# One program for the third mixture's choice, and a loop in TensorE's part of the second mixture

**Profiler page.** How to read it: one execution, slowest core, us unless ns; L and a number is a source line. 1 busy time by engine, 2 the same in 40 slices (tenths; PEclk the granted TensorE clock), 3 DMA queues, 4 the chain that set the end, 5 groups by cost and what they waited for, 6 DMA issues and landing times. The chain is left out here.

```text
span 2269.6 us, 36516 instructions
## 1 busy us (share of the span) xinstructions
PE 1670.2 (74%) x11025; PEld 1179.1 (52%) x11025; DVE 919.2 (40%) x2442; ACT 717.1 (32%) x1792; POOL 595.1 (26%) x717
## 2 busy tenths in 40 slices
PE   3699997185798638997349457877887668977693
PEld 2355554032365338997226344776873224646682
DVE  1156663656254431221857564322551312642000
ACT  0345553023554303443021201222223234640151
POOL 0000000001010171222810077732734710211324
PEclk8789997596855758999559658998998878555596
DMA  1390000240000217775100013999992100000382
GB/s 39 98 276 1 2 1 10 81 134 1 5 2 1 63 29 202 228 227 149 43 11 1 8 43 91 345 322 287 342 323 66 45 11 1 2 1 9 107 263 73
DMA packets 252807, 223.73 MB, mean 99 GB/s; under 512 B 26179, under 2 KB 230693, under 8 KB 252568
## 3 DMA queue, kind: packets, MB, share of 16 engines
q1 hardware_dynamic: 184242, 149.49, 22.1%
q0 software_dynamic: 19712, 40.01, 5.6%
q10 hardware_dynamic: 48704, 32.38, 4.6%
HBM read 165.26 MB, written 57.44 MB: 98 GB/s over the span
## 5 line engine op out<-in xcount | busy, mean ns | idle before, releaser
L3112 PE MATMUL moe2x_bank<-moe2x_xT,moe2x_w 128*128 128x128 f32 x1056 | 140.2, 289 | 45.3 <-issue 42.9
L2978 POOL DMA_INDIRECT slots_in<-moe2x_xtok,moe2x_slot x144 | 150.1, 1042 | 84.0 <-issue 84.0
L3112 PEld LDWEIGHTS moe2x_bank<-moe2x_xT,moe2x_w 128*128 128x128 f32 x1056 | 129.5, 200 | 54.5 <-issue 40.2
L1820 PE MATMUL expert_y_ps<-expert_w,expert_hid 128*90 128x128 f32 x1024 | 123.5, 274 | 0.0
L1852 ACT ACTIVATE expert_hid<-expert_hid_ps,moe_b1T 128x180 f32<-128x180 f32 x256 | 84.2, 411 | 121.7 <-PE expert_hid_ps L1808 121.7
L1820 PEld LDWEIGHTS expert_y_ps<-expert_w,expert_hid 128*90 128x90 f32 x1024 | 114.4, 160 | 0.1
L3335 DVE COPY moe2x_xT<-moe2x_bank 128x512 f32<-128x512 f32 x66 | 45.6, 691 | 159.9 <-PE moe2x_bank L3100 159.7
L567 POOL TENSOR_TENSOR h<-h,lstm_h1T 128x64 f32<-128x64 f32 x45 | 20.9, 465 | 338.3 <-DVE lstm_h1T L543 338.3
L282 ACT ACT_TABLE_LOAD x12 | 15.4, 1283 | 287.6 <-PEq L80 287.6
L2988 POOL DMA_INDIRECT moe_got<-slots_out,moe_slot_back x72 | 77.6, 1078 | 91.0 <-DMA slots_out<-moe2x_y 69.3
L2836 POOL DMA_INDIRECT moe_got<-slots_out,moe_slot_back x72 | 77.5, 1077 | 83.2 <-SPq L60 61.6
(11 more groups left out here) (568 smaller groups left out, 3851.7 us busy)
## 6 DMA issues: line engine op xcount, KB each, us to landing
moe2x_w<-in_L_ffn_W SPq DMA_DIRECT2D x198, 192.0 KB
expert_w<-in_L_ffn_w SPq DMA_DIRECT2D x128, 256.0 KB
slots_in<-zeros SPq DMA_DIRECT2D x1, 16896.0 KB, 61.8
moe2x_rows<-slots_in SPq DMA_DIRECT2D x66, 256.0 KB, 5.4
slots_out<-moe2x_y ACTq DMA_DIRECT2D x66, 256.0 KB, 5.2
moe2x_w<-in_L_ffn_W ACTq DMA_DIRECT2D x66, 192.0 KB, 5.2
sink_gates<-gate_rows SPq DMA_DIRECT2D x6, 1920.0 KB, 8.2
experts_w<-in_L_ffn_W SPq DMA_DIRECT2D x16, 514.0 KB
```

Of the source, the lines that this page charges most:

```text
L1820: mm = pe.matmul(out, hid[p][:, f, s * HC:(s + 1) * HC], w2[g][:, f, :], start=(f == 0), stop=(f == HID - 1))
L2978: pool.indirect_dma_start(out=slots_in, out_offset=bass.IndirectOffsetOnAxis(ap=slot[:, j, t:t + 1], axis=0), in_=xtok[:, j, :], in_offset ...
L3112: mm = pe.matmul(up_ps[p][f][:, b * P:(b + 1) * P], w[r][:, b, f * P:(f + 1) * P], xT[p][:, b * P:(b + 1) * P], start=True, stop=True)
```

**Old kernel.**

| | before |
|---|---|
| median of 3 runs | 2268.26 us |
| lowest, highest | 2264.14, 2271.6 us |
| the profiled execution | 2271.12 us |
| its span | 2269.6 us |
| its mean granted TensorE clock | 0.779 of full speed |
| TensorE matmuls busy | 1670.2 us (74%) |
| VectorE busy | 919.2 us (40%) |
| ScalarE busy | 717.1 us (32%) |
| GpSimd busy | 595.1 us (26%) |

**Computes.**

```python
# second mixture: 64 experts, 6 per token, and two shared experts
logits = x @ Wr
probs = softmax(logits); top_w, top_i = top_k(probs, 6); top_w /= sum(top_w)
routed = sum over e of swiglu(x, Wg[e], Wu[e], Wd[e]) * gate[:, e]
out = shared + routed + x

# third mixture: 8 experts, 1 per token; the gate of a single choice is 1
router_logits = xf @ Wr + br
topk_logits, topk_idx = top_k(router_logits, 1)
topk_gates = softmax(topk_logits)
oe = relu(xf @ W1[e] + b1[e]) @ W2[e] + b2[e]      # for the token's expert e
out = where(topk_idx == e, topk_gates * oe, 0)
```

**Patch.**

`choose_experts` and `dispatch` give way to one program, `place_single`, in which TensorE and ScalarE work on chunks written out, with two buffers; VectorE handles all 24 tiles in one go; the sums over the tiles ahead come from five doubling steps (`STEPS` is 1, 2, 4, 8, 16) on VectorE; and the positions of all 24 tiles come from three products into one bank. ScalarE, not VectorE, copies the turned token rows to `xtok`. In `swiglu_moe` TensorE's groups 0 to 9 are written out, 10 to 29 are a loop with a body of ten groups that runs twice, and 30 to 65 are written out. In the loop the numbers that waits compare with come from registers.

```diff
-def choose_experts(nc, k, name, Wr, br, s):
+def place_single(nc, k, name, Wr, br, s, slots_in):
...
+    STEPS = [1 << n for n in range(NTT.bit_length()) if 1 << n < NTT]
...
+        summed = run[len(STEPS) % 2]
         @block.gpsimd
...
             pool.drain().then_inc(const_ready, 1)
+            pool.wait_ge(slots_ready, 2)
+            for j in range(NTT):
+                if j % QT == 0:
+                    pool.wait_ge(x_ready, j // QT + 2)
+                pool.indirect_dma_start(out=slots_in, out_offset=bass.IndirectOffsetOnAxis(ap=s.slot[:, j, 0:1], axis=0),
+                                        in_=s.xtok[:, j, :], in_offset=None, bounds_check=s.blocks * P - 1,
+                                        oob_is_err=False).then_inc(stored, 16)
+            pool.wait_ge(stored, 16 * NTT)
 
         @block.tensor
         def _(pe):
             pe.wait_ge(const_ready, 2)
...
+            def logits(i):
+                if i >= 2:
+                    pe.wait_ge(lt_ready, i)
+                pe.matmul(lt_ps[i % 2][:, 0:LC], wr[:], k.n[:, ts(i, LC)], start=True, stop=True).then_inc(lt_done, 1)
+
+            def turn(i):
+                if i >= 2:
+                    pe.wait_ge(x_ready, i)
+                for q in range(QT):
+                    mm = pe.transpose(x_ps[i % 2][:, q, :], k.n[:, i * LC + q * TT:i * LC + (q + 1) * TT], k.ident[:])
+                mm.then_inc(x_turned, 1)
+
+            logits(0)
+            for i in range(NLC):
+                if i + 1 < NLC:
+                    logits(i + 1)
                 pe.wait_ge(lt_ready, i + 2)
                 for q in range(QT):
...
+                    mm = pe.transpose(lg_ps[:, QT * i + q, :], lt[i % 2][:, q * TT:(q + 1) * TT], k.ident[0:E, 0:E])
+            mm.then_inc(lg_done, 1)
+            for i in range(2):
+                turn(i)
+            pe.wait_ge(counted, 2)
+            pe.matmul(small_ps[:, 0:E], k.ones[0:TT, 0:TT], summed[:, NTT - 1, :], start=True, stop=True).then_inc(totalled, 1)
             pe.wait_ge(taken_ready, 2)
...
+            pe.transpose(small_ps[0:E, 0:TT], taken[:], k.ident[0:TT, 0:TT]).then_inc(taken_turned, 1)
+            cols = cum_ps[:, 0:NTT * E]
+            pe.matmul(cols, s.lower[:], s.both[:].rearrange("p j e -> p (j e)"), start=True, stop=False, skip_group_check=True)
+            pe.matmul(cum_ps[:, E:NTT * E], k.ones[0:TT, 0:TT], summed[:, 0:NTT - 1, :].rearrange("p j e -> p (j e)"), start=False,
+                      stop=False, skip_group_check=True)
             pe.wait_ge(takenT_ready, 2)
...
+            pe.matmul(small_ps[:, 0:E], takenT[:], s.lower[0:E, 0:E], start=True, stop=True).then_inc(first_done, 1)
+            pe.wait_ge(first_ready, 2)
+            pe.matmul(cols.rearrange("p (j e) -> p j e", e=E), k.ident[0:TT, 0:TT],
+                      s.first[:].unsqueeze(1).to_broadcast([TT, NTT, E]), start=False, stop=True, skip_group_check=True).then_inc(cum_done, 1)
+            for i in range(2, NLC):
+                turn(i)
...
         @block.scalar
         def _(act):
...
+            for i in range(NLC):
                 act.wait_ge(lt_done, i + 2)
...
+                act.activation(lt[i % 2][:], lt_ps[i % 2][:, 0:LC], ACT.Identity, bias=bias[:, 0:1]).then_inc(lt_ready, 1)
+            act.wait_ge(lg_done, 2)
+            act.copy(lg[:], lg_ps[:]).then_inc(lg_ready, 1)
+            for i in range(NLC):
+                act.wait_ge(x_turned, i + 2)
+                act.copy(s.xtok[:, ts(i, QT), :], x_ps[i % 2][:]).then_inc(x_ready, 1)
 
         @block.vector
         def _(dve):
             dve.wait_ge(const_ready, 2)
...
+            dve.wait_ge(lg_ready, 2)
+            for j in range(NTT):
+                dve.max(best[:, j, :], lg[:, j, :])
+            dve.drain()
+            for j in range(NTT):
+                dve.max_index(besti[:, j, :], best[:, j, :], lg[:, j, :])
+            dve.drain()
+            dve.tensor_copy(bestf[:], besti[:, :, 0])
+            dve.drain()
+            dve.tensor_tensor(s.both[:], s.iota[:].unsqueeze(1).to_broadcast([TT, NTT, E]),
+                              bestf[:].unsqueeze(2).to_broadcast([TT, NTT, E]), ALU.is_equal)
+            dve.drain()
+            dve.tensor_copy(run[0][:], s.both[:])
+            dve.drain()
+            for n, step in enumerate(STEPS):
+                old, new = run[n % 2], run[(n + 1) % 2]
+                dve.tensor_copy(new[:, 0:step, :], old[:, 0:step, :])
+                dve.tensor_tensor(new[:, step:NTT, :], old[:, step:NTT, :], old[:, 0:NTT - step, :], ALU.add)
+                dve.drain()
+            dve.drain().then_inc(counted, 1)
...
+            dve.wait_ge(cum_done, 2)
+            dve.tensor_tensor(at[:], cum_ps[:, 0:NTT * E].rearrange("p (j e) -> p j e", e=E), s.both[:], ALU.mult)
+            dve.drain()
+            dve.tensor_reduce(slot_f[:], at[:], AX_X, ALU.add)
+            dve.drain()
+            dve.tensor_copy(s.slot[:, :, 0], slot_f[:])
+            dve.drain().then_inc(slots_ready, 1)
...
-def dispatch(nc, k, name, s, slots_in, shared=None):
...
@@ swiglu_moe, tensor
-            def turn(n):
-                r = n % RING
-                pe.wait_ge(rows_in[r], 16 * (n // RING) + 17)
-                if n >= 1:
+            def early(n, before):
+                return isinstance(n, int) and n < before
+
+            def turn(n, r, ring):
+                pe.wait_ge(rows_in[r], 16 * ring + 17)
+                if not early(n, 1):
                     pe.wait_ge(xT_ready, n + 1)
...
+            def body(n, at, ring):
+                r = at % RING
+                up(n, at % 2, r, ring + at // RING)
+                if not (isinstance(n, int) and n == ALL - 1):
+                    turn(n + 1, (r + 1) % RING, ring + (at + 1) // RING)
+                if not early(n, 1):
+                    down(n - 1, (at - 1) % 2, (at - 1) % RING)
...
-            turn(0)
-            for n in range(ALL):
-                up(n)
-                if n + 1 < ALL:
-                    turn(n + 1)
-                if n >= 1:
-                    down(n - 1)
-                    for j in mixes_behind(n - 1):
-                        turn_back(j)
-            down(ALL - 1)
+            ROUND = 2 * RING
+            ROUNDS = len(groups(0)) // ROUND
+            turn(0, 0, 0)
+            for n in range(ROUND):
+                body(n, n, 0)
+            with pe.Fori(1, ROUNDS) as i:
+                for at in range(ROUND):
+                    body(ROUND * i + at, at, 2 * i)
+            for n in range(ROUND * ROUNDS, ALL):
+                body(n, n, 0)
+                for j in mixes_behind(n - 1):
+                    turn_back(j)
+            down(ALL - 1, (ALL - 1) % 2, (ALL - 1) % RING)
...
-        yield from choose_experts(nc, k, "route3", Wr, br, s)
-        dispatch(nc, k, "dispatch3", s, slots_in)
+        yield from place_single(nc, k, "place3", Wr, br, s, slots_in)
```

More of the change, by code:

```diff
@@ L2226, in __init__ @@
         self.table = c.sb("table", [1, self.blocks], I32)
-def choose_experts(nc, k, name, Wr, br, s):
-    E, TOP, soft = s.E, s.TOP, br is None
+def place_single(nc, k, name, Wr, br, s, slots_in):
+    E = s.E
     spans = -(-s.blocks // TT)
+    STEPS = [1 << n for n in range(NTT.bit_length()) if 1 << n < NTT]
     with Core(nc, name) as c:
         wr, bias = c.sb("wr", [P, E]), c.sb("bias", [E, 1])
[L2238 to L2247, removed]
+        iota_i, fill_i, number_i = c.sb("iota_i", [TT, E], I32), c.sb("fill_i", [TT, MOST_BLOCKS], I32), c.sb("number_i", [TT, spans], I32)
+        fill, number = c.sb("fill", [TT, MOST_BLOCKS]), c.sb("number", [TT, spans])
+        yield [(wr[:], Wr), (bias[:], br.rearrange("(e o) -> e o", o=1))]
+        lt = [c.sb(f"lt{p}", [E, LC]) for p in range(2)]
+        lg = c.sb("lg", [TT, NTT, E])
+        best, besti = c.sb("best", [TT, NTT, 8]), c.sb("besti", [TT, NTT, 8], U32)
+        bestf = c.sb("bestf", [TT, NTT])
+        run = [c.sb(f"run{p}", [TT, NTT, E]) for p in range(2)]
         count = c.sb("count", [TT, E])
@@ L2251, in choose_experts @@
         passed_end, owner = c.sb("passed_end", [TT, spans, E]), c.sb("owner", [TT, spans])
[L2252 to L2259, removed]
+        at, slot_f = c.sb("at", [TT, NTT, E]), c.sb("slot_f", [TT, NTT])
+        lt_ps, lg_ps = [c.ps(f"lt_ps{p}", [E, BANK]) for p in range(2)], c.ps("lg_ps", [TT, NTT, E])
+        x_ps = [c.ps(f"x_ps{p}", [TT, QT, P]) for p in range(2)]
+        cum_ps, small_ps = c.ps("cum_ps", [TT, BANK]), c.ps("small_ps", [TT, BANK])
+        stored = c.pool_dma_sem("stored")
+        const_ready, lt_done, lt_ready, lg_done, lg_ready, x_turned, x_ready, counted, totalled = (
+            c.sem(n) for n in ("const_ready", "lt_done", "lt_ready", "lg_done", "lg_ready", "x_turned", "x_ready", "counted", "totalled"))
+        taken_ready, taken_turned, takenT_ready, first_done, first_ready, cum_done, slots_ready, owner_ready, owner_turned = (
```

(162 more changed lines are left out.)

**Predicted.** It took the chain to GpSimd's scatters as the third mixture's bound and DMA transfers as the second's. An earlier first scatter (17 us) and unpaused scatters (17) sum to 34, the loop 0: 2234 us, range 2223 to 2246.

**After the run.** New time over old: 0.9835, so faster.

| | before | with the change |
|---|---|---|
| median | 2266.26 us (4 runs) | 2229.94 us (4 runs) |
| lowest, highest | 2264.14, 2271.6 us | 2223.83, 2234.8 us |
| span of the profiled execution | 2269.6 us | 2226.3 us |
| its mean granted TensorE clock | 0.779 | 0.791 |

The ratio is 0.9835, with a 95% interval of 0.9803 to 0.9867: 30 to 45 us less. Runs of one kernel differ by some 7 to 11 us here, so the medians place the gain less sharply than the timelines do.

The account below looks back on a forecast made before the run.

Parts of the forecast that it names:

- The scatters without pauses: Third mixture's dispatch: 24 scatters at a pitch of 1.30 us last 31 us instead of 48, gaining 17 us.
- The first scatter: Third mixture's choice and dispatch: GpSimd's first scatter starts near 2064 instead of 2081, 17 us earlier.
- logits and turns: Third mixture's choice, TensorE: six logits of 1.76 us and six turns of about half a microsecond end by about 2046.
- starts, positions and slots: Third mixture, between the count near 2058 and the first scatter near 2064: about 6 us more.
- a little earlier: Third mixture's choice: logits and turns end somewhat before about 2046 if TensorE's clock rises; no size given.
- 48 products becoming one: Third mixture's count: products that held the count back until 2064.46 become one, so the count comes near 2058.
- The loop: Second mixture's first half: shorter TensorE code relieves little, jumps and register waits cost little; 0 to 5 us either way, likeliest 0.
- The strongest way to a slower kernel: Second mixture: register waits cost 2.7 us in each of twenty looped groups, 54 us; kernel about 2288 us; chance of slower 0.04.

**Why the prediction was right, and where it was short.**

The forecast was 2234 us, 34 less than before, with a range of 2223 to 2246; 2229.94 was measured, 36.3 less than before by the medians. The mechanism held; one of its two terms was too small. The timelines show 40.9 us gained where 34 were forecast; that the total came out closer than that lies within the spread of the runs, and is luck.

**The main cause** is the new program in the third mixture. With it alone, and TensorE's second-mixture groups written out as before, the kernel took 2228.19 us against 2270.06 (ratio 0.9809, interval 0.9775 to 0.9844). The stage from GpSimd's first instruction to the experts' first product shrank by 40.9 us in the trace, from 106.4 to 65.5, and by just as much without the loop.

**The scatters without pauses: forecast 17 us, measured 17.3.** The forecast read a pitch of 1.30 us off the scatters within a chunk and held that 24 of them would run at that pitch once they no longer waited for VectorE chunk by chunk. They do: 30.03 us from the first to the last, against 47.32. VectorE was only the last link of that wait: it had itself waited 37.3 us for TensorE's 18 products per chunk. That these were the brake is shown by the run in which 18 such products per chunk were put back ahead of the turns of the token rows: with all slots written just as early, the pauses returned, and the stage grew by 13.0 us. What the pitch consists of did not change, 0.99 us of GpSimd and 0.30 between two. The Trainium skill ("DMA: Bandwidth & Descriptors", section "SWDGE vs HWDGE vs iDMA") says that a core of GpSimd computes the descriptors of its transfers in software. The trace agrees as far as it goes: each scatter kept GpSimd busy for 0.99 us, whether its slots had been ready long before or just then.

**The first scatter: forecast 17 us earlier, measured 23.6.** This is the term that was mis-sized, and 6.6 of the 6.9 us by which the stage gained more than forecast. From the first logits the forecast gave 13.6 us to logits and turns, 12 to VectorE up to the count, and 6 to starts, positions and slots. Measured were 9.1, 9.8 and 6.6, counted from the first logits to the first scatter. Two causes:

- The forecast costed one chunk's logits (one product, a pair of matmul records) at 1.76 us, as in the rows of before, where the granted clock was 0.50 (1.2 GHz) through the whole choice; it named the rise of the clock only as "a little earlier". With a chunk ahead, TensorE starts with two such pairs back to back, toward their end the clock rises to its upper level (2.4 GHz), and a pair takes 0.97 us; so it was in all three traces with the chunk ahead. With the chunk ahead taken out and everything else left, TensorE paused 0.74 us per chunk, the clock stayed at 0.50, a pair took 1.77 us, and the first scatter came 9.0 us later. That is the lookahead and the clock together: by the two traces 4.1 us less idle time and 4.9 us less busy time. The forecast had counted on the first, since its 13.6 us hold no pauses; the second is its miss of 4.5 us. The Trainium skill ("TensorE: Matmul & The Clock Gate", section "Part 1: The HAM clock gate") lists two states of TensorE's clock, 1.2 and 2.4 GHz. The granted clock of 0.50 beside the pairs of 1.77 us and of 1.00 beside those of 0.97 us agrees with that.
- VectorE's terms were added up with room: 24 MAX8 took 1.73 us, not 2.2, the one-hot with the running sums about 3.3, not 4, and the step from the sums to the count 0.74, where 2.5 had been left for it; ScalarE's copy of the logits, which the forecast left out, took 0.5 of that back. What the forecast calls 48 products becoming one are 24 products in the program, shown as 48 records, that become one product, shown as two. They took 9.77 us, the one 0.57.

```profile
2032.40:2054.40 22.00, 13.79 (x36) 3.44 (x36) 12.20 (x120) 3.91 (x6) 0.00 (x0) 0.50 0.00 0
```

```profile
2054.65 9.77 PE L2291 MATMUL route_tot_ps<-moe_both,ones 120*120 120x8 f32 x48 [2.93 <-DVEq L2359]
```

Both rows are of the kernel before: the choice (busy time by engine, then the clock, 0.50), and the products of the count.

How the 23.6 us divide, by the two traces: 0.3 ahead of the first logits, 3.8 in the choice including the running sums, 9.4 at the count (VectorE's wait for it fell from 10.10 to 0.74), and 10.2 between the count and the first scatter, where the owners, a barrier and the first chunk's products stood. The choice gains only 3.8, though the lookahead is worth 9.0, because VectorE's work ran beside TensorE's chunks before and now comes behind them all: it ended 2.6 us after the last turn before and ends 9.0 us after it now. The last two parts were read from the traces alone; no run took them apart.

**The loop: forecast 0, within 5 us either way; no effect shown.** The loop in the second mixture alone gave a ratio of 0.9982 (0.996 to 1.0004); a gain of up to 9 us by that interval is not ruled out. The reason given, that transfers set the pace there, fits the rows: the DMA share is the same to the second digit in the trace with the change and in that of before, 1.06 and 1.01 in the same two stretches, and TensorE's waits without a releaser in the profile are about as long, 24.6 us against 22.8. That these waits are for weights was argued and not shown. The strongest way to a slower kernel, 2.7 us more in each looped group, did not come about: the 33 groups of the first half took 140.8 us with the loop and 142.8 without.

**What to carry to other kernels.**

When scatters, or any transfers that one engine issues one by one, wait at every chunk for a little work elsewhere, look at their pitch inside a chunk: pitch times count is what the stage can come down to, if the addresses and the rows are there in time; with all addresses made and the rows late, the pauses came back. Many tiny products that only add up counts can cost as much as the products that do the work: 9.77 us for the count, where six chunks of logits took 10.6. Sums over tiles in a few wide steps on VectorE took their place here, 2.3 us for five steps and 0.57 for one product. When a short stage of TensorE's is read from a trace, note the clock of its rows: a rewrite that takes the pauses out may also change the clock, so forecast the stage at both levels.

**What was not expected of the hardware.**

In the run with 18 products per chunk put back, TensorE was busy without a gap for 39.9 us, mostly with products of 8 columns, each behind a load of its weights, and its granted clock stayed at half all the while. In the kernel before, the clock was at half through the stretch in `dispatch` too, with 48.06 of 51.70 us busy. Each is one row of stretches (busy time by engine, then clock):

```profile
2049.40:2089.30 39.90, 39.90 (x202) 39.56 (x201) 1.44 (x6) 2.34 (x4) 20.02 (x20) 0.50 0.11 32
```

```profile
2070.30:2122.00 51.70, 48.06 (x238) 47.61 (x238) 9.36 (x47) 3.55 (x6) 19.98 (x20) 0.50 0.09 24
```

In the kernel with the change the clock was at full behind two back-to-back products of 480 columns, the logits of two chunks:

```profile
2029.65:2032.90 3.25, 3.25 (x8) 0.63 (x8) 0.00 (x0) 0.81 (x2) 0.00 (x0) 0.60 0.00 0
2032.90:2039.70 6.80, 6.38 (x39) 2.81 (x37) 0.48 (x7) 3.75 (x7) 0.00 (x0) 1.00 0.00 0
```

So a row that shows TensorE busy throughout does not say that it ran at the upper level; the clock has to be read beside it.
